# Two element-wise products of a recurrent attention stage move from VectorE to GpSimd

**Profile.** How to read it: one execution, slowest core, us unless ns; L and a number is a source line. 1 busy time by engine, 2 the same in 40 slices (tenths; PEclk the granted TensorE clock), 3 DMA queues, 4 the chain that set the end, 5 groups by cost and what they waited for, 6 DMA issues and landing times.

```text
span 1203.5 us, 15801 instructions; the slowest of 8 cores (1193.1 to 1203.5 us)
## 1 busy us (share of the span) xinstructions
PE 965.0 (80%) x4736; PEld 402.1 (33%) x4736; DVE 557.3 (46%) x837; ACT 695.1 (58%) x1002; POOL 29.4 (2%) x36
## 2 busy tenths in 40 slices
PE   1577656787758887666799999999999998996588
PEld 0122222333323333222443533434343432332233
DVE  5567776598865433333532323232323322323553
ACT  6665665686657443333365666777676876564600
POOL 0000000000000001000000000000000000000000
PEclk9778878898878888888899999999999998998899
DMA  9320005400032006000011111101030201000033
GB/s 205 110 83 11 14 9 84 83 19 18 14 67 95 1 1 70 0 1 1 1 19 23 19 23 19 19 1 19 2 53 1 36 1 70 1 1 1 18 114 149
DMA packets 45231, 44.27 MB, mean 37 GB/s; under 512 B 20224, under 2 KB 33248, under 8 KB 44640
## 3 DMA queue, kind: packets, MB, share of 16 engines
q0 software_dynamic: 28128, 16.78, 10.5%
q1 hardware_dynamic: 13904, 20.20, 5.1%
q10 hardware_dynamic: 3120, 6.29, 1.6%
HBM read 45.36 MB, written 10.49 MB: 46 GB/s over the span
## 4 chain that ended last, share of the span: by engine, by line
PE 58%; ACT 15%; DVE 12%; issue 10%; DMA 4%; DVEq 0%; ACTq 0%; SPq 0%
PE PJ L481 15%; PE PS L542 7%; PE PT L573 7%; PE PJ L526 6%; PE PT L575 5%; PE PJ L517 4%; DMA REG<-REG 3%; PE PT L363 3%; ACT REG L1061 3%; PE PJ L376 3%; PE PT L353 2%; PE PJ L389 2%; ACT LNT L1036 2%; ACT REG L902 2%; DVE REG L721 2%
## 5 line engine op out<-in xcount | busy, mean ns | idle before, releaser
L1061 ACT ACTIVATE REG<-PS 128x1024 bf16<-128x1024 f32 (+1 forms) x320 | 272.5, 894 | 154.6 <-PE PS L551 86.0
L481 PE MATMUL PJ<-LNT,W 128*128 128x512 bf16 x512 | 124.9, 407 | 38.7 <-DVE XT L777 38.7
L481 PE MATMUL PJ<-BIG,W 128*128 128x512 bf16 x512 | 123.3, 397 | 9.6 <-DVE XT L777 9.5
L573 PE MATMUL PT<-REG 128*128 128x512 bf16 (+1 forms) x320 | 114.0, 356 | 21.1 <-ACT REG L1070 21.1
L526 PE MATMUL PJ<-LNT,W 128*128 128x512 bf16 x512 | 122.5, 383 | 7.7 <-DVE XT L777 7.7
L396 PE MATMUL PS<-REG 128*128 128x512 bf16 x128 | 57.9, 452 | 75.2 <-DVE PS L747 32.9
L777 DVE TENSOR_TENSOR XT<-XT,PJ 128x512 f32<-128x512 f32 x96 | 64.8, 685 | 115.1 <-PE PJ L481 115.1
L542 PE MATMUL PS<-REG 64*128 64x512 bf16 (+1 forms) x320 | 114.0, 356 | 1.8 <-ACT REG L1061 0.5
L545 PE MATMUL PS<-REG 64*128 64x512 bf16 (+1 forms) x320 | 114.7, 358 | 0.0
L575 PE MATMUL PT<-REG 128*128 128x512 bf16 (+1 forms) x320 | 112.2, 351 | 0.0
L1036 ACT ACTIVATE LNT<-XT 128x512 bf16<-128x512 f32 x96 | 59.3, 617 | 85.3 <-PE PJ L481 75.1
(11 more groups left out here) (103 smaller groups left out, 1243.2 us busy)
## 6 DMA issues: line engine op xcount, KB each, us to landing
yT<-XT SPq DMA_DIRECT2D x32, 256.0 KB, 2.1
XT<-xT ACTq DMA_DIRECT2D x3, 2048.0 KB, 10.6
REG<-REG SPq DMA_DIRECT2D x32, 112.0 KB, 2.1
XT<-xT SPq DMA_DIRECT2D x2, 1024.0 KB, 9.7
W<-wk POOLq DMA_DIRECT2D x2, 1024.0 KB, 11.9
W<-wv POOLq DMA_DIRECT2D x2, 1024.0 KB, 18.5
W<-woa POOLq DMA_DIRECT2D x2, 1024.0 KB, 12.5
W<-wts POOLq DMA_DIRECT2D x2, 1024.0 KB, 11.6
```

Of the source, the lines that this page charges most:

```text
L481: ins = t.matmul(PJ2[u % 2], ws[k // 4][:, k % 4 * D + mb * 128: k % 4 * D + mb * 128 + 128], sub(src, k, c), start=(k == 0), stop=(k == N ...
L573: t.matmul(PTA[:, o:o + n], vb[:, v0:v0 + 128], ep[:, 0:n], start=(kt == 0), stop=(kt == last))
L1061: s.activation(two(ep)[:, :, 0:n], two(ps[:])[:, :, 0:n], AF.Exp).then_inc(s_exp, 1)
```

**Old kernel.**

| what | value |
|---|---|
| time, median of 2 runs | 1,204.67 us (1,203.92 to 1,205.42) |
| profiled execution, its own time | 1,205.07 us |
| its span, slowest core | 1,203.5 us |
| spans of the 8 cores | 1,193.1 to 1,203.5 us |
| TensorE busy | 965.0 us (80%) |
| ScalarE busy | 695.1 us (58%) |
| VectorE busy | 557.3 us (46%) |
| GpSimd busy | 29.4 us (2%), 36 instructions |
| shares of the chain that ended last | TensorE 58%, ScalarE 15%, VectorE 12%, issue 10%, DMA 4% |

**Computes.**

```python
k_real = (x @ Wk).reshape(Bb, Tt, H, D)
v = (x @ Wv).reshape(Bb, Tt, H, D)
k = exp(1j * (k_real * PHASE_SCALE))
rotors = exp(1j * (t[:, None, None] * freqs))[None]
# step(v, binder, probe) = real(cumsum(v * binder, axis=1) * probe) / sqrt(t + 1)
out_pos = step(v, rotors, conj(rotors))
k_shifted = roll(k, 1, axis=1).at[:, 0].set(0.0)
out_assoc = step(v, conj(k_shifted), k)
out = out_pos * g_pos + out_assoc * g_assoc
return out.reshape(Bb, Tt, HD) @ Wo
```

**Modification.** The two functions that form the products move from VectorE's program into GpSimd's, with the same operands, shapes and waits, and their semaphores get new names. GpSimd's program, which so far only issued weight loads and filled constants, now runs a loop over the units; in iteration i it forms phi of unit i and then theta of unit i-1. Two pairs of weight loads that stood in its program one behind another now stand in iterations 13 and 18 of this loop. VectorE's loop loses the two calls. Whoever waited for v_pp or v_pa (TensorE's sums, ScalarE's eviction of V, the shifted copies) waits for g_pp or g_pa instead; one such line is shown.

```diff
                 if i < NU:
                     vector_fraction(v, i)
-                if 0 <= i - 1 < NU:
-                    vector_bind_theta(v, i - 1)
-                if i < NU:
-                    vector_bind_phi(v, i)
                 if 0 <= i - 2:
                     vector_probe(v, i - 2)
...
+        def gpsimd_bind_phi(g, n):
+            h, m = n // 16, n % 16
+            tab = TAB[h][:, m % 4 * 1024:m % 4 * 1024 + 1024]
+            if m == 0:
+                g.wait_ge(s_tc, 10)
+            g.wait_ge(s_v, n + 1)
+            if n >= 2:
+                g.wait_ge(t_cph, n - 1)
+            g.tensor_tensor(
+                two(PP2[n % 2]),
+                V3[n % 3].unsqueeze(1).broadcast_to([128, 2, 512]),
+                two(tab), ALU.mult).then_inc(g_pp, 1)
+
+        def gpsimd_bind_theta(g, n):
+            g.wait_ge(s_cos, n + 1)
+            g.wait_ge(d_vs[n % 2], 48 * (n // 2 + 1))
+            if n >= 2:
+                g.wait_ge(t_cth, n - 1)
+            g.tensor_tensor(
+                two(PA2[n % 2]),
+                VS2[n % 2].unsqueeze(1).broadcast_to([128, 2, 512]),
+                two(CS3[n % 3]), ALU.mult).then_inc(g_pa, 1)
+
         def gpsimd_program(g):
             g.wait_ge(d_x0a, 16)
             cols(g, WS[0], wk_d, 0, 512).then_inc(d_wk[0], 16)
             g.wait_ge(d_x0b, 16)
             cols(g, WS[2], wv_d, 0, 512).then_inc(d_wv[0], 16)
-            g.wait_ge(v_ap2, 2 * 4)
-            cols(g, WS[1], wk_d, 512, 512).then_inc(d_wk[1], 16)
-            cols(g, WS[3], wv_d, 512, 512).then_inc(d_wv[1], 16)
-            g.wait_ge(t_kr, 16)
-            rows4(g, WS[0], woa_d, 0).then_inc(d_wo, 16)
-            g.wait_ge(t_v, 16)
-            rows4(g, WS[2], woa_d, 1).then_inc(d_wo, 16)
+            for i in range(NU + 1):
+                if i < NU:
+                    gpsimd_bind_phi(g, i)
+                if i:
+                    gpsimd_bind_theta(g, i - 1)
+                if i == 13:
+                    g.wait_ge(v_ap2, 2 * 4)
+                    cols(g, WS[1], wk_d, 512, 512).then_inc(d_wk[1], 16)
+                    cols(g, WS[3], wv_d, 512, 512).then_inc(d_wv[1], 16)
+                if i == 18:
+                    g.wait_ge(t_kr, 16)
+                    rows4(g, WS[0], woa_d, 0).then_inc(d_wo, 16)
+                    g.wait_ge(t_v, 16)
+                    rows4(g, WS[2], woa_d, 1).then_inc(d_wo, 16)
...
-            t.wait_ge(v_pa, n + 1)
+            t.wait_ge(g_pa, n + 1)
...
```

More of the change, by code:

```diff
@@ L211, in build_program @@
         s_eth, s_eph, s_tr = sem("seth"), sem("seph"), sem("str")
-        v_n, v_f, v_pp, v_pa = sem("vn"), sem("vf"), sem("vpp"), sem("vpa")
+        v_n, v_f, g_pp, g_pa = sem("vn"), sem("vf"), sem("gpp"), sem("gpa")
         v_qth, v_qph, v_sum, v_gate, v_o = (sem("vqth"), sem("vqph"),
@@ L246, in sync_program @@
                 if n >= 2:
-                    s.wait_ge(v_pa, n - 1)
+                    s.wait_ge(g_pa, n - 1)
                 s.dma_start(out=dst[0:112, :], in_=src[1:113, :]).then_inc(
@@ L413, in tensor_phi @@
             h, m = n // 16, n % 16
-            t.wait_ge(v_pp, n + 1)
+            t.wait_ge(g_pp, n + 1)
             if m and m % 4 == 0:
@@ L682, in vector_fraction @@
             v.tensor_sub(u, u, NBUF).then_inc(v_f, 1)
[L684 to L705, removed]
         def vector_probe(v, n):
@@ L955, in scalar_v @@
             if n >= 3:
-                s.wait_ge(v_pp, n - 2)
-                s.wait_ge(v_pa, n - 2)
+                s.wait_ge(g_pp, n - 2)
+                s.wait_ge(g_pa, n - 2)
             s.activation(V3[n % 3], PJ2[1], AF.Copy).then_inc(s_v, 1)
```

**Estimate beforehand.** The prediction took VectorE as fullest engine and expected its SBUF products and GpSimd's reads to exclude each other: 21.7 + 16 us, some 37 per four units, +4 for each of eight groups, +32, plus a shade for clock: 1,238 us (1,192 to 1,274).

**Outcome.** New time over old: 1.0614, so slower.

With the products on GpSimd the kernel takes 1,283.35 us (median of 11 runs) against 1,205.43 us before (median of 10): a ratio of 1.0614, 95% interval 1.0586 to 1.0643, slower by some 74 us. The profiled execution took 1,279.6 us, its slowest core 1,278.0 us.

What follows compares the result with a forecast made beforehand.

Steps and rivals of the forecast that it cites:

- VectorE is the fullest engine, and relief would give back 24 us if nothing held it: Mid-stage, four units: VectorE busy 27.2 of 33 us, 21.7 after the move; unhindered, about 30 us, eight groups returning 24.
- strongest other side: VectorE and GpSimd run side by side, ScalarE and TensorE setting the pace: 1,181 us; chance 0.13 for faster by over 2%.
- A product on GpSimd takes about 2.0 us: Each moved 1,024-element product: between 0.9 and 2.7 us judging by a GpSimd fill, taken as 2.0, 16 us per four units.
- If the two exclude each other, four units take some 4 us more, +32 us in all: VectorE's SBUF products and GpSimd's reads exclude each other: 21.7 + 16 us, some 37 per four units; chance 55 in 100.
- 16 us of GpSimd's work fit beside 33 us: Four units mid-stage: GpSimd's eight products, 16 us in all, would fit beside the 33 us that the units take.
- A shade more for the lower clock of a TensorE that waits longer: Small unsized addition to the +32 us: TensorE, waiting longer, would run at a lower clock.

**Why the prediction was right in its direction and wrong in its size.**

The forecast was 1,238 us (1,192 to 1,274), because GpSimd's reads of SBUF would hold VectorE's products; measured were 1,283.35 us, +6.1%. The holding is there, and without anything else would have come out at +31 us, near the +32 forecast. A second cost, for which the forecast's sum has no term, came on top: a loop that GpSimd's order makes, some 43 us.

**The main cause.** Moving the two products to GpSimd has two costs of about equal size, and a gain. The figures are differences from the kernel before, as timed along with each. The gain: without the two products on VectorE, and with nothing in its way, the kernel takes 1,179 us, 26 us less (theta put ahead of phi on GpSimd, and constant fills of like length in place of the products). The first cost is that VectorE and GpSimd hold each other up when both read SBUF: with real products, theta still first, it is +31 us, so 57 us more. The second is a loop made by GpSimd's order: with phi first, as the change has it, it is +74 us, 43 us more. -26 + 57 + 43 gives the 74. The costs overlap: with the loop but without the reads (fills, phi first) it is +34 us, so the loop costs 60 us where it stands alone, and the holding on top of it 40 us. The loop is shown by pairs of kernels that differ in nothing but the order. The size of the holding is less sure: with fills TensorE sums constants, and its busy time is some 1.1 us lower in four units, which over eight groups might be up to 9 of the 57 us (an estimate; not tried apart).

**"VectorE is the fullest engine, and relief would give back 24 us if nothing held it."** The total came out, and by luck. That was the prediction's strongest other side, with 1,181 us, from 3 us in each of eight groups of four units; the kernel with theta first and fills that read nothing took 1,179 us. But the later groups, from which the 3 us were worked out, gave only some 2 us each (31.8 and 30.9 us, before 33.5 and 33.2), and from the third carry turn to the sixth that kernel was even 5.5 us behind the kernel before (138.4 and 132.9 us); both pairs of weight loads fall into that stretch there, one of them before it in the kernel before, and whether that is the reason stays open. What it gained lies in the early groups, where VectorE also normalises: 40.3 and 38.8 us against 48.2 and 49.5.

**"A product on GpSimd takes about 2.0 us."** Nearly right: 2.12 us undisturbed, 2.57 us where it met VectorE, against 0.69 us on VectorE; four units kept GpSimd busy for 19.2 us, not 16.

**"If the two exclude each other, four units take some 4 us more, +32 us in all."** The mechanism is right, and the total close for the kernel in which it was alone the cost: with theta ahead of phi, 1,239.65 us, +2.6%, or 31 us. That the total fits so well is in part luck: each of the later groups lost some 6 us and not 4 (39.7 and 38.8 us against 33.5 and 33.2), and the units up to the third carry turn only some 10 us in all. In the kernel after, a sum of two SBUF inputs that takes 0.69 us alone, begun just after GpSimd's product, lasted 2.65 us and ended 0.55 us after it. When GpSimd only wrote, this sum and the gating product were back at 0.69 and 1.23 us. With two products a unit that nobody waits for put on GpSimd beside the kernel before, VectorE's products of 0.69 us took 2.38 us under them and the time rose by 6.9%. The Trainium skill ("SBUF — State Buffer", "Who interferes with whom") says that a VectorE instruction with two SBUF inputs contends with a GpSimd instruction that reads SBUF, not with one that only writes, and that the later of the two blocks; these traces agree in both halves.

**"16 us of GpSimd's work fit beside 33 us."** This is the step that failed. It compared sums of work, didn't ask when GpSimd may start, and so put the new order at nothing; it was worth 43 us. In the trace after, GpSimd was busy for 19.2 of 49.8 us, and idle ahead of phi for 30.6 us, because phi of unit i waits until TensorE has closed unit i-2 and freed one of two buffers. On VectorE theta of unit i-1 came first; in the change it comes after phi, so it inherits that wait. TensorE's matmuls of V (of unit i+1) and phi's sums of unit i-1 come after theta in its program, and the eviction of these sums ends phi's next wait: 2.1 us of phi, 2.58 us of theta, 1.0 us of theta's sums, 1.7 or 3.4 us of V, phi's sums, the eviction of 1.1 us and phi's rest, 10 to 12.3 us round the loop; of TensorE's larger pieces of work only K's matmuls fall beside it. Theta put first (1,239.65 us) or a third buffer for phi (1,242.98 us) took the loop away, to the same time. The same order with both products on VectorE cost nothing measurable (1,210.84 us, ratio 1.0024, interval 0.9992 to 1.0056): there VectorE stood idle ahead of phi for TensorE's sums only 6.8 us in 67, where GpSimd did for 30.6 us in 50, and the chain that ended last ran through VectorE's products and probe steps, at some 6.5 us a unit.

**"A shade more for the lower clock of a TensorE that waits longer."** Under-sized. In the groups that lost most the granted clock was 0.77 and 0.82, before 0.90; V's eight matmuls, after TensorE's wait of 3.3 us for theta, took 3.41 us at the lower level against 1.74 us. That is 1.7 us of a loop of 12 us. It follows from the loop: with theta first the granted clock was 0.87 and 0.91 again.

The early units bear this out. There VectorE's normalisation already made four units last 48 to 50 us, and a loop of 12 us a unit adds little: 50.5 and 51.6 us after. Most of the loss is in the later units, where 33 us became 48 to 50.

**What to carry to other kernels.**

Before moving an operation to GpSimd, list what VectorE does from SBUF beside it: in the overlaps read here one of the two paid, and two products a unit that nobody waited for cost 6.9%. And price a move by what the operation waits for in its new queue, not by the engine's busy time: an operation that waits for a late event, put ahead of one that an early consumer needs, can close a loop; here it did with products of 2.1 to 2.6 us, and not with those of 0.69 us. When the order can't be changed, one more buffer for the first does the same.

**What the runs showed of the hardware that was not expected.**

VectorE's rounding step, a one-input operation in float32 (SBUF to SBUF, 0.42 us), was stretched by GpSimd's fills, which read nothing, while its operations with two inputs were not. From the timeline of the kernel with fills and phi first:

```profile
352.42 0.95 POOL L317 MEMSET REG<- 128x1024 bf16 x1
352.48 0.42 DVE L736 TENSOR_TENSOR REG<-REG 128x512 bf16<-128x512 bf16 x1
352.84 0.80 DVE L711 TENSOR_SCALAR REG<-REG 128x512 f32<-128x512 f32 x1
353.31 0.58 POOL L318 MEMSET SCR<- 128x256 bf16 x1
```

L736, with two inputs, runs under a fill at its usual 0.42 us; L711 takes 0.80 us, and the small fill 0.58 us in place of 0.31. It cost little here, since this step was not in the chain.
